# Exponentials of the four-head units in the second cross-attention: from PSUM, one per head, with the negated maximum as bias

**Profiler page.** One profiled execution on the slowest core, in us unless ns is written; L12 is line 12 of the kernel. 1 busy time (PEld: TensorE's weight loads), 2 busy tenths in 40 slices (PEclk: granted clock), 3 DMA queues, 4 the chain that ended last, 5 costly groups with the idle time before them and its releaser, 6 DMA issues. The chain is left out here.

```text
span 1191.2 us, 17564 instructions
## 1 busy us (share of the span) xinstructions
PE 1044.7 (88%) x6166; PEld 421.4 (35%) x6166; DVE 781.8 (66%) x1598; ACT 623.7 (52%) x1086; POOL 539.6 (45%) x391
## 2 busy tenths in 40 slices
PE   3579999999999999999878888889768886799997
PEld 2223323232232323232233334344334453444443
DVE  6875565656555664666278677676379886766665
ACT  5345655555455545454445655665537663545453
POOL 5515665656565566566330222222247441155554
PEclk9689999999999999999989999999979998899998
DMA  5000000000000000000030000000000000000000
GB/s 159 1 1 1 1 1 1 1 1 1 1 1 2 1 1 1 1 1 1 1 117 10 10 11 8 13 10 11 1 1 1 1 1 1 1 1 10 10 9 10
DMA packets 10849, 12.35 MB, mean 10 GB/s; under 512 B 2005, under 2 KB 9739, under 8 KB 10507
## 3 DMA queue, kind: packets, MB, share of 16 engines
q1 hardware_dynamic: 10763, 11.22, 3.0%
HBM read 8.07 MB, written 1.05 MB: 8 GB/s over the span
## 5 line engine op out<-in xcount | busy, mean ns | idle before, releaser
L613 POOL TENSOR_TENSOR x_acc<-x_acc,x_p 128x1024 f32<-128x1024 f32 (+1 forms) x95 | 224.1, 2359 | 83.6 <-ACT x_p L840 82.1
L690 DVE TENSOR_REDUCE x_pm<-psum 128x2 f32<-128x1024 f32 x128 | 156.6, 1225 | 121.6 <-PE psum L69 121.4
L840 ACT ACTIVATE x_p<-psum 128x512 f32<-128x512 f32 x256 | 138.9, 595 | 154.4 <-PE psum L69 154.4
L69 PE MATMUL psum<-x_p,x_v 128*64 128x512 f32 (+1 forms) x640 | 173.6, 620 | 0.0
L1321 DVE TENSOR_REDUCE a_nm<-psum 128x2 f16<-128x768 f32 (+1 forms) x96 | 100.6, 1052 | 57.4 <-PE psum L69 57.1
L1213 POOL TENSOR_SCALAR_AFFINE_SELECT a_p<-a_p 128x512 f32<-128x512 f32 x64 | 49.0, 766 | 196.5 <-ACT a_p L1498 196.5
L613 POOL TENSOR_TENSOR x_acc<-x_p 128x1024 f32<-128x1024 f32 x32 | 75.2, 2350 | 138.0 <-ACT x_p L840 138.0
L2132 POOL TENSOR_TENSOR moe_hl<-moe_hm,moe_hh 128x512 f16<-128x512 f32 x68 | 79.0, 1162 | 118.1 <-ACT moe_hh L2258 118.1
L1498 ACT ACTIVATE a_p<-psum 128x1024 f32<-128x1024 f32 (+1 forms) x96 | 84.6, 881 | 72.2 <-PE psum L69 71.4
L1817 POOL TENSOR_TENSOR x_e<-x_e,x_ge 128x462 f32<-128x462 f32 (+1 forms) x48 | 50.4, 1055 | 55.6 <-ACT x_e L1947 55.4
L2264 ACT ACTIVATE moe_sg<-psum 128x512 f32<-128x512 f32 x68 | 40.6, 597 | 65.7 <-PE psum L69 65.2
(11 more groups left out here) (385 smaller groups left out, 2198.4 us busy)
## 6 DMA issues: line engine op xcount, KB each, us to landing
ffn_gu<-in_gate_up SPq DMA_DIRECT2D x1, 2176.0 KB, 8.6
a_kbd<-a_kg SPq DMA_DIRECT2D x64, 32.0 KB, 1.8
ffn_dn<-in_down SPq DMA_DIRECT2D x1, 1088.0 KB, 10.9
xall<-in_x SPq DMA_DIRECT2D x4, 256.0 KB, 3.4
out<-xall SPq DMA_DIRECT2D x4, 256.0 KB, 2.3
wT<-in_square SPq DMA_DIRECT2D x1, 704.0 KB, 6.6
xw<-in_L_xattn_Wq SPq DMA_DIRECT2D x1, 512.0 KB, 6.4
xw<-in_L_xattn_Wk SPq DMA_DIRECT2D x1, 512.0 KB, 7.2
```

The source lines that it names most:

```text
L69: return nc.tensor.matmul(o, lhsT, rhs, start=start, stop=stop, skip_group_check=True)
L613: nc.gpsimd.tensor_tensor(dst, first, pr[0:k, c, :, :], ALU.add).then_inc(sum_done, 1)
L690: ins = nc.vector.tensor_reduce(pm[:, g, c, k::2, 0], psum[:, w:w + 2, :], AX.X, ALU.max)
L840: nc.scalar.activation(pr[0:k, c, e, :], psum[0:k, S0 + e, :], ACT.Exp, bias=mcol[0:C, b:b + 1] if c == NT else 0.0).then_inc(exp_done, 1)
```

**Old kernel.**

- time, median of 3 runs: 1191.59 us (1190.35 to 1192.88)
- profiled execution, its own time: 1193.28 us
- its span: 1191.2 us
- busy share, TensorE / VectorE / ScalarE / GpSimd: 88% / 66% / 52% / 45%
- mean granted TensorE clock: 0.962 of full speed
- the stage's first and last exponential begin at: 881.6 us, 984.8 us
- VectorE busy in 900 to 920 us: 19.59 of 20 us
- ScalarE busy in 900 to 920 us: 15.98 of 20 us

**Reference program.**

```python
def _L1_xattn_ref(query, key, value, Wq, bq, Wk, bk, Wv, bv, Wo, bo):
    ...
    rel = jnp.einsum('bhqd,bhkd->bhqk', q, k) * scale
    k_per_query = max(1, int(K * SPARSITY))          # int(77 * 0.1) = 7
    top_rel = jax.lax.top_k(rel, k_per_query)[0]
    threshold = top_rel[..., -1:]
    attn = jnp.where(rel < threshold, -jnp.inf, rel)
    attn = jax.nn.softmax(attn, axis=-1)
    out = jnp.einsum('bhqk,bhkd->bhqd', attn, v)
    out = out.transpose(0, 2, 1, 3).reshape(B, Q, D)
    return out @ Wo.T + bo
```

**Change tried.** In the units of four heads (`u == 2`) VectorE no longer subtracts the maximum. It writes the negated maxima of the four heads, [128, 4], into a new tile `nmax`, and raises `c_d` with that. ScalarE takes the exponential of each head by itself, 77 columns straight from the PSUM bank, with the head's column of `nmax` as bias; it waits for the comparison too (`c_sel`), and raises `c_e` after the fourth. TensorE waits on `c_e`, besides `c_sel`, before it reuses a bank that held such a unit. The units of six heads stay as they are.

```diff
+            nmax = sb(ctx, "x2_nmax", [P, 2, 4])
...
                     if k >= RING:
                         dve.wait_ge(c_e, k - RING + 1)
-                    nc.vector.tensor_tensor(dd[:, k % RING, 0:nh, :], s,
-                                            top8[:, n % 2, H, 0:1].broadcast_to([P, nh, C]), ALU.subtract
-                                            ).then_inc(c_d, 1)
+                    if u == 2:
+                        nc.vector.tensor_scalar(nmax[:, n % 2, :], top8[:, n % 2, H, 0], -1.0, None, ALU.mult
+                                                ).then_inc(c_d, 1)
+                    else:
+                        nc.vector.tensor_tensor(dd[:, k % RING, 0:nh, :], s,
+                                                top8[:, n % 2, H, 0:1].broadcast_to([P, nh, C]), ALU.subtract
+                                                ).then_inc(c_d, 1)
...
-                    nc.scalar.activation(ee[:, k % RING, 0:nh, :], dd[:, k % RING, 0:nh, :], ACT.Exp).then_inc(c_e, 1)
+                    if k % 3 < 2:
+                        nc.scalar.activation(ee[:, k % RING, 0:nh, :], dd[:, k % RING, 0:nh, :], ACT.Exp
+                                             ).then_inc(c_e, 1)
+                        return
+                    act.wait_ge(c_sel, k + 1)
+                    for j in range(nh):
+                        ins = nc.scalar.activation(ee[:, k % RING, j, :], psum[:, S0 + k % NS, j * C:(j + 1) * C],
+                                                   ACT.Exp, bias=nmax[:, k // 3 % 2, j:j + 1])
+                    ins.then_inc(c_e, 1)
...
                     if k >= NS:
                         pe.wait_ge(c_sel, k - NS + 1)
+                        if (k - NS) % 3 == 2:
+                            pe.wait_ge(c_e, k - NS + 1)
```

**Outcome.** The edit cost 0.77% of the run time.

| | before | after |
|---|---|---|
| time, median | 1191.54 us (6 runs, 1190.35 to 1192.88) | 1199.86 us (6 runs, 1198.04 to 1203.43) |
| profiled execution, its own time; its span | 1193.28 us; 1191.2 us | 1199.84 us; 1197.9 us |
| the stage, first MAX8 to the last batch statistics | 879.9 to 1003.7 us | 878.9 to 1010.8 us |

The kernel became slower: the ratio is 1.0077, with a 95% interval from 1.0063 to 1.0092. In the profiled executions the loss lies inside the changed stage, which took 131.9 us in place of 123.8 us; what follows it took 187.1 us against 187.5 us.

A forecast was written before the change was run, and what follows sets the result against it. VectorE was taken to set the pace except around batch boundaries, where TensorE does. About ten plain steps gaining 1.5 us, less up to 0.8 us once or twice, gave about 1 us off: 1190.8 us, range 1186.5 to 1196.0.

The forecast's parts named there:

- the negation at 0.1 us: VectorE, four-head units: negating four numbers estimated at 0.1 us, from a 254 ns reciprocal on 16.
- 0.3 us a step: VectorE: about 0.4 us of subtraction goes, 0.1 us of negation comes; 4.8 us in 16 steps, as a ceiling.
- The four exponentials: ScalarE, four-head units: four of 77 columns estimated at 1.3 us against one of 0.46 us, 0.85 us more a step.
- the strongest way to the other side: Score loop: each exponential costs 0.41 us, the loop takes 6.4 us, 16 steps lose 0.25 us each: 1195.6 us.
- The loop between TensorE and ScalarE: Score loop: exponentials hold the PSUM bank against the scores of the step after next; 4.6 us grows to 6.0 us.
- plain step: Score-loop step without batch-boundary waits: 0.15 us gained, not 0.3 us; about ten give 1.5 us.
- a step where nothing stalls: Score loop: VectorE sets the pace without gaps, 6.16 us from one unit of head group 0 to the next.
- 0.8 us, once or twice: Steps where ScalarE is late, as with the normalisation at 906.87: up to 0.8 us lost, once or twice.
- 1.5 - 0.8 = 0.7 us: Whole stage: 1.5 us gained in about ten plain steps, less 0.8 us lost where ScalarE is late; given as about 1 us.
- savings around the batch boundaries: Batch boundaries: VectorE waits for TensorE's turned outputs, 12.3 us idle in the reciprocals; savings there gain nothing.

**Why the prediction was wrong.**

The prediction said 1190.8 us, a gain of about 1 us, in a range from 1186.5 to 1196.0 us; the kernel took 1199.86 us.

**The step that failed: the negation at 0.1 us.** The prediction took the subtraction off VectorE, put a negation of four numbers in its place at 0.1 us, estimated from the 254 ns of a reciprocal on 16 numbers, and so had 0.3 us a step to spend. The negation took 488 ns on average, 0.17 to 0.80 us, against 478 ns for the subtraction: the saving was gone before it was spent. The reciprocal reads PSUM; the negation reads and writes SBUF, and while GpSimd was in a multiplication it ended only when that ended (884.50 us beside 884.47 us, 901.68 us beside 901.66 us). This is the main cause of the measured time. With the negation alone given one input in PSUM it took 161 ns, which takes 16 x 0.327 = 5.2 us off VectorE, and the ratio fell from 1.0077 to 1.0024: 6.3 us of a loss of 9.2 us by the ratios, 4.4 us of 8.3 us by the medians. With nothing but the negation added to the kernel before the ratio was 1.0094.

The Trainium skill states such a wait in "SBUF — State Buffer", section "SBUF: two separate sides": VectorE in a two-port mode and GpSimd take one port pair as an exclusive lock for a whole instruction, and whoever comes second is blocked. Its "VectorE: DVE Perf Modes", section "What auto-detection actually checks", says that an instruction with a single source gets such a mode when source and destination lie in SBUF and their outermost dimensions are both even or equal (here both are 4). The traces agree as far as they go: 0.17 us with GpSimd idle, up to 0.80 us with it busy, and 161 ns always once an operand was in PSUM; the mode in which an instruction ran is not seen in them.

The trace of the kernel before had shown it already. Its timeline has a VectorE instruction on 16 numbers, SBUF to SBUF, next to GpSimd:

```profile
867.90 2.26 POOL L1797 TENSOR_TENSOR x_kbd<-x_kT,headmask 128x1232 f32<-128x1232 f32 x1
867.99 2.20 DVE L1832 TENSOR_SCALAR rs<-rsi 128x16 int32<-128x16 int32 x1
870.23 0.17 DVE L1835 SCALAR_TENSOR_TENSOR rs<-rs 128x16 f32<-128x16 f32 x1
```

It took 2.20 us where its like take 0.17 us, and it ended with GpSimd's instruction. Nor does a second input help when it lies in SBUF too. Elsewhere in the kernel before, an instruction with two inputs in SBUF, of the same operation as the mended negation, waited in the same way:

```profile
541.01 2.35 POOL L613 TENSOR_TENSOR x_acc<-x_p 128x1024 f32<-128x1024 f32 x1 [1.90 <-ACT x_p L840]
...
541.96 1.43 DVE L168 SCALAR_TENSOR_TENSOR rs<-rs 128x12 f32<-128x12 f32 x1
```

It ended at 543.39, GpSimd's at 543.36; the one on 12 numbers just before, at 540.94 with GpSimd idle, took 0.11 us. So what freed the mended negation was the input in PSUM, and not the other operation or the second input.

**The four exponentials.** The prediction put them at 1.3 us in place of 0.46 us; they took 0.97 us. So the strongest way to the other side that it named, four at 0.41 us each, is not what happened. Yet even 0.5 us more hurt: with the negation mended, one exponential in place of four moved the ratio from 1.0024 to 0.9986, 4.5 us. By the Trainium skill ("ScalarE: Activation LUTs", section "What ACT_TABLE_LOAD costs") one such activation with a per-partition bias takes about 280 ns and 0.833 ns a column, an estimate of 344 ns for 77 columns; the trace has 328 ns.

**The loop between TensorE and ScalarE.** The prediction held that TensorE, which must wait for the exponentials before it writes the next scores into their bank, closes a loop of 6.0 us with ScalarE, so that a plain step gains 0.15 us of the 0.3 us. The wait is there: with the negation mended, scores at 911.71 stood behind 0.89 us of waiting for the exponentials, and in the next step VectorE waited 2.27 us for a turned output. But it did not hold the plain steps. With the negation mended the first six took 5.35 us in place of 5.68 us, and three of the later ones 5.84 us in place of 6.16 or 6.17 us, the whole 0.3 us. (The 6.16 us that the prediction took for a step where nothing stalls holds the work on a turned output, which the first six steps do not have.) The loss sits in few steps and was mis-sized: 0.8 us, once or twice, was predicted, and the sum took it once, 1.5 - 0.8 = 0.7 us. With the negation mended one step, the second behind a normalisation, took 8.21 us in place of 6.16 us, and all that the first six had gained was gone. In the changed kernel this step took 7.73 us, and the one at the next batch boundary 9.55 us in place of 8.32 us. With only the new waits in the kernel before, the ratio was 1.0045 (1.0022 to 1.0069).

**The end of the stage was left out.** The prediction counted steps, and had no term for what comes behind the last scores. The part from the last step on took 30.6 us in place of 27.1 us. The timelines, first the kernel before, then the kernel after:

```profile
983.62 0.67 DVE L1879 MAX8 x_top<-psum 128x8 f32<-128x77 f32 x4
...
985.20 0.57 ACT L1934 COPY al<-psum 128x512 f32<-128x512 f32 x1
...
985.82 1.16 PE L69 MATMUL psum<-wT,al 128*128 128x128 f32 x8 [0.94 <-ACT al L1934]
```

```profile
987.23 0.67 DVE L1880 MAX8 x_top<-psum 128x8 f32<-128x77 f32 x4
...
987.47 1.17 POOL L1818 TENSOR_TENSOR x_e<-x_e,x_ge 128x462 f32<-128x462 f32 x1 [1.41 <-ACT x_e L1953]
...
987.93 0.73 DVE L1885 TENSOR_SCALAR x_nmax<-x_top 128x4 f32<-128x4 f32 x1
988.58 0.47 DVE L1893 TENSOR_TENSOR x_ge<-psum,x_top 128x308 f32<-128x308 f32 x1
...
989.16 0.97 ACT L1958 ACTIVATE x_e<-psum,x_nmax 128x77 f32<-128x77 f32 x4 [0.81 <-DVE x_ge L1893]
...
990.00 0.60 ACT L1939 COPY al<-psum 128x512 f32<-128x512 f32 x1
990.66 2.08 PE L69 MATMUL psum<-wT,al 128*128 128x128 f32 x8 [2.16 <-ACT al L1939]
```

From the last unit's MAX8 to the copy that TensorE waits for it is 990.00 - 987.23 = 2.77 us; before, it was 985.20 - 983.62 = 1.58 us. The negation behind GpSimd, the exponentials behind the comparison, and their 0.97 us stand one after another in it, and TensorE waited 2.16 us for this copy in place of 0.94 us. For the other 2.3 us the profile shows TensorE's granted clock, 0.89 on average in this part against 1.00 before; this is one execution of each kernel. With the negation mended and the four exponentials kept, the part took 26.9 us.

**What stays open.** With negation and exponentials mended the saving on VectorE, 0.3 us in each of 16 steps, should give up to 4.8 us, and 0.14%, about 1.6 us (0.9 us by the medians), came. VectorE's waits for turned outputs rose from 12.3 to 15.9 us in that kernel, so most of the saving went into them, as the prediction had said of savings around the batch boundaries. What makes TensorE late there was not shown. The held bank is a candidate: TensorE's scores waited 2.2 us for these exponentials in that kernel, and the new waits alone gave the ratio 1.0045, but in that profiled execution the stage was only 1.2 us longer. Open too is how much of the loss came through TensorE's clock: in the profiled executions it was granted at 0.94 in the changed stage, against 0.98 before and 0.98 again with the negation mended, and the same matmuls were busy for 107.5 us, 104.0 us and 102.4 us.

**What to carry to other kernels.**

Before a small VectorE instruction is put where GpSimd works, look at where its operands lie: with all its inputs and its result in SBUF, its time can be what is left of GpSimd's instruction, however small it is (0.17 us alone, up to 0.80 us here); an operand in PSUM kept it at 161 ns. A trace often shows the case already, as a tiny instruction with a long time that ends together with GpSimd's. When a piece of work moves to an engine off the critical path, list who waits for it in order, the end of the stage too: here half a microsecond more a step on ScalarE, which was busy for half of the span but for 15.98 of 20 us in the middle of this stage, cost 4.5 us.

**What the runs showed of the hardware.**

- An instruction of VectorE on four numbers, SBUF to SBUF, took 169 to 1199 ns, as long as GpSimd's instruction beside it still ran; those that had to wait ended 0.02 to 0.03 us behind it. When ScalarE's work was made shorter, the mean of these times rose from 488 to 606 ns, since GpSimd's work moved.
- With one of its two inputs in PSUM the instruction took 160 to 162 ns in 16 of 16 cases, GpSimd busy or not. With both inputs in SBUF the same operation took 1.43 us beside GpSimd (on 12 numbers, in the kernel before).
- Beside GpSimd's memsets, which read nothing, the kernel before has an instruction on four numbers with one input in SBUF that took 0.45 us (at 600.54, ending with a memset), and ones with two inputs in SBUF that took 0.16 us (from 601.03 on).
- Where TensorE had waited 2.16 us, its next eight matmuls took 2.08 us; the same eight had taken 1.16 us in the kernel before, behind 0.94 us of waiting. The granted clock was 0.58 from 990 to 992 us, so part of this stretch ran at the lower of the two levels, 1.2 GHz. Here a longer wait of TensorE cost more than its own length. Executions of one kernel differ in the same sense: with only the new waits added, 1192.93 us at a mean granted clock of 0.963 and 1203.88 us at 0.951.
